# VectorE's cos product moved to the head of its step, and a reordered lead-in, in a fused attention and expert block

## The diff under test

1. In VectorE's step, by_cos (the product of part_ps and cos) comes first, ahead of high_out, add_out and low_out.
2. The first group's weights and the first expert's w1 are loaded from ScalarE's queue, at its start; the identity, cos and sin come right behind x on SyncE's queue. The constants have semaphores of their own, waited for where each is used.
3. The transposes of x's second half, the cast to its high half and its low half move from the first step of the lead-in to the second, behind the second of four expert units. Transposes run tile by tile, each waiting only for its own tile of x.
4. VectorE makes the low half of x's first half before the variances of the second. The warm-up has 17 matmuls instead of 22.

```diff
-WARM_UP = 22
+WARM_UP = 17
...
             for n in range(X_LOADS):
                 ts = slice(n * TILES // X_LOADS, (n + 1) * TILES // X_LOADS)
                 sp.dma_start(acc[:, ts, :], x_v[:, ts, :]).then_inc(x_in[n], 16)
-            load_group(0)
-            load_expert(w1_raw, w1_v, 0, w1_in)
             sp.dma_start(ident[:, :], ident_c).then_inc(ident_in, 16)
+            sp.dma_start(cos_sb[:, :], cos_t).then_inc(cos_in, 16)
+            sp.dma_start(sin_sb[:, :], sin_t).then_inc(sin_in, 16)
             sp.dma_start(rw_raw[:, :, :], rw_v).then_inc(rw_in, 16)
-            sp.dma_start(cos_sb[:, :], cos_t).then_inc(const_in, 16)
-            sp.dma_start(sin_sb[:, :], sin_t).then_inc(const_in, 16)
...
             def transpose_x(half):
 
-                pe.wait_ge(xn_done, (half + 1) * TILES // 2)
-                for k in range(KC):
-                    for t in range(TILES // 2):
+                for t in range(TILES // 2):
+                    pe.wait_ge(xn_done, half * TILES // 2 + t + 1)
+                    for k in range(KC):
                         last = nc.tensor.transpose(xt_ps[half * KC + k][:, t * P:(t + 1) * P],
                                                    xn(half * TILES // 2 + t)[:, k * P:(k + 1) * P], ident[:, :])
-                    last.then_inc(xt_mm, 1)
+                        if t == TILES // 2 - 1:
+                            last.then_inc(xt_mm, 1)
...
                 piece(pieces[1])
+                if lead_in(g) and i == 2:
+                    transpose_x(1)
                 if lead_in(g) and i == 3:
                     router()
...
-                if lead_in(g) and i == 1:
-                    transpose_x(1)
...
+            def load_first():
+
+                q0 = pack_v[:, :, 0:GROUP * P]
+                k0 = pack_v[:, :, HEADS * P:(HEADS + 1) * P]
+                v0 = pack_v[:, :, (HEADS + KV_HEADS) * P:(HEADS + KV_HEADS + 1) * P]
+                act.dma_start(wa_raw[:, :, slot_cols(K_SLOT)], k0).then_inc(wa_in, 16)
+                act.dma_start(w1_raw[:, :, :], w1_v[0]).then_inc(w1_in, 16)
+                act.dma_start(wa_raw[:, :, Q0_SLOT * P:V_SLOT * P], q0).then_inc(wa_in, 16)
+                act.dma_start(wa_raw[:, :, slot_cols(V_SLOT)], v0).then_inc(wa_in, 16)
+
+            load_first()
             deviations(0)
...
-            high_x(1)
-            act.wait_ge(const_in, 16 * 8)
+            act.wait_ge(taps_in, 32)
...
                 if units[1]:
                     high_unit(units[1])
+                if lead_in(g) and i == 2:
+                    high_x(1)
                 if units[2]:
                     tanh(units[2])
...
             moments(1)
+            low_x(0)
             variances(1)
-            low_x(0)
             normalise(1)
...
-            low_x(1)
...
+                pg, p = issued_before(g, i, 1)
+                rotated = part_exists(pg) and PARTS[p][0] != V_SLOT
+                if rotated:
+                    by_cos(pg, p)
                 _, i1, u1 = unit_at(g, i, -2)
                 if unit_exists(u1):
                     high_out(i1, u1)
...
                 if unit_exists(u1):
                     low_out(i1, u1)
-                pg, p = issued_before(g, i, 1)
-                rotated = part_exists(pg) and PARTS[p][0] != V_SLOT
-                if rotated:
-                    by_cos(pg, p)
...
                 piece(1)
+                if lead_in(g) and i == 2:
+                    low_x(1)
```

More of the change, by code:

```diff
@@ L216, in block_kernel @@
         ident_in, const_in, rw_in, wo_in, wa_in = sem("ident_in"), sem("const_in"), sem("rw_in"), sem("wo_in"), sem("wa_in")
+        cos_in, sin_in, taps_in = sem("cos_in"), sem("sin_in"), sem("taps_in")
         w1_in, w2_in, w3_in, stored = sem("w1_in"), sem("w2_in"), sem("w3_in"), sem("stored")
@@ L435, in _ @@
                 sp.dma_start(conv[:, n * 2 * KV_HEADS:(n + 1) * 2 * KV_HEADS],
-                             flat.to_broadcast([P, 2 * KV_HEADS])).then_inc(const_in, 16)
+                             flat.to_broadcast([P, 2 * KV_HEADS])).then_inc(taps_in, 16)
             sp.dma_start(own_side[:, :], window).then_inc(const_in, 16)
@@ L977, in shift_logits @@
                                         ALU.subtract).then_inc(shifted, 2)
-            dve.wait_ge(const_in, 16 * 8)
+            dve.wait_ge(taps_in, 32)
             nc.vector.tensor_scalar(conv[:, 0:2 * KV_HEADS], conv[:, 0:2 * KV_HEADS], -SCALE, None,
@@ L995, in rank_experts @@
             def rank_experts():
+                dve.wait_ge(const_in, 16 * 4)
                 ahead = before[:, :].unsqueeze(1).to_broadcast([P, TILES, EXPERTS * EXPERTS])
@@ L1054, in by_cos @@
                 wait(dve, taken, part_no(g, p) + 1)
+                if g == 0 and p == 0:
+                    dve.wait_ge(cos_in, 16)
                 if p in (2, 6):
@@ L1231, in _ @@
                 low_weights("wa", 0, slot)
-            pool.wait_ge(const_in, 16 * 8)
+            pool.wait_ge(sin_in, 16)
             def by_sin(g, p):
```

## The computation

```python
xn  = layernorm(x)                              # x: 1024 tokens x 256
qkv = xn @ W_pack                               # 16 query heads, 8 key and 8 value heads of 128
q, k = rope(q, cos, sin), rope(k, cos, sin)     # x1*c - x2*s, x2*c + x1*s
k, v = causal_conv2(k, conv_k), causal_conv2(v, conv_v)   # w0*previous + w1*own
probs = softmax(where(mask, q @ k.T / sqrt(128), min))    # window of 128 keys
attn  = (probs @ v) @ W_o
gates = normalised top 4 of softmax(xn @ router_w)        # 8 experts
h1 = silu(xn @ w1[e]);  h2 = silu(h1 @ w2[e]);  out_e = h2 @ w3[e]   # 256-512-512-256
result = x + attn + sum_e gates[:, e] * out_e
```

## Where the time went without the edit

| what | value |
|---|---|
| time, median of 3 runs | 653.34 us (651.72 to 653.7) |
| profiled execution: time, span | 652.58 us, 649.9 us |
| TensorE matmul busy | 623.6 us (96%) |
| VectorE busy | 484.6 us (75%) |
| ScalarE busy | 421.2 us (65%) |
| GpSimd busy | 478.3 us (74%) |
| granted TensorE clock, mean | 0.997 of full speed |
| chain that ended last | TensorE 79%, VectorE 8%, issue 5%, ScalarE 4%, GpSimd 1%, DMA 1% |

### Profiler output for the unedited kernel

One profiled execution on the slowest core, in us unless ns is written; L12 is line 12 of the kernel. 1 busy time (PEld: TensorE's weight loads), 2 busy tenths in 40 slices (PEclk: granted clock), 3 DMA queues, 4 the chain that ended last, 5 costly groups with the idle time before them and its releaser, 6 DMA issues.

```text
span 649.9 us, 11207 instructions
## 1 busy us (share of the span) xinstructions
PE 623.6 (96%) x3704; PEld 549.0 (84%) x3704; DVE 484.6 (75%) x906; ACT 421.2 (65%) x956; POOL 478.3 (74%) x396
## 2 busy tenths in 40 slices
PE   6899999999999999999999999999999999999986
PEld 6577888898989888898988989889888988889875
DVE  6668587886887768786778868877787867787665
ACT  4856786666767667666766667676666667666631
POOL 3585879777896868868697778968788686975642
PEclk9999999999999999999999999999999999999989
DMA  7320101002010111101111020100211000000001
GB/s 259 138 97 1 58 26 66 33 1 66 18 66 32 34 49 66 33 2 50 33 66 33 2 66 17 66 33 5 79 52 46 1 2 18 1 0 2 1 1 66
DMA packets 23192, 27.31 MB, mean 42 GB/s; under 512 B 1888, under 2 KB 16736, under 8 KB 23136
## 3 DMA queue, kind: packets, MB, share of 16 engines
q1 hardware_dynamic: 23136, 26.60, 12.1%
HBM read 25.55 MB, written 1.05 MB: 41 GB/s over the span
## 4 chain that ended last, share of the span: by engine, by line
PE 79%; DVE 8%; issue 5%; ACT 4%; POOL 1%; DMA 1%; SPq 0%; POOLq 0%; DVEq 0%; ACTq 0%
PE part_ps L519 12%; PE h_ps L615 12%; PE h_ps L617 11%; PE h_ps L616 11%; PE y_ps L642 6%; PE wo_ps L586 6%; PE h_ps L642 6%; PE o_ps L573 6%; PE s_ps L534 2%; PE s_ps L533 2%; PE s_ps L532 2%; PE pt_ps L559 2%; DVE unit_sb L1118 1%; DVE rot L1059 1%; DVE acc L1136 1%
## 5 line engine op out<-in xcount | busy, mean ns | idle before, releaser
L1118 DVE SCALAR_TENSOR_TENSOR unit_sb<-unit_sb,h_ps 128x512 f32<-128x512 f32 x128 | 87.6, 684 | 98.6 <-ACT unit_sb L833 98.6
L1272 POOL TENSOR_TENSOR h_lo<-unit_sb,h_hi 128x512 fp32r<-128x512 f32 x64 | 90.9, 1420 | 45.0 <-ACT h_hi L840 45.0
L840 ACT CAST h_hi<-unit_sb 128x512 fp32r<-128x512 f32 x128 | 79.7, 622 | 55.9 <-DVE unit_sb L1118 54.4
L615 PE MATMUL h_ps<-h_hi,w_hi 128*128 128x512 f32 x256 | 101.2, 396 | 2.5 <-POOL w_lo L1224 2.5
L1264 POOL TENSOR_TENSOR pt_lo<-pt,pt_hi 128x512 fp32r<-128x512 f32 (+1 forms) x62 | 79.7, 1285 | 30.2 <-ACT pt_hi L812 30.2
L803 ACT ACTIVATE st<-st,low 128x128 f32<-128x128 f32 x128 | 50.4, 396 | 78.4 <-DVE low L1049 78.4
L616 PE MATMUL h_ps<-h_lo,w_hi 128*128 128x512 f32 x256 | 100.2, 391 | 0.0
L617 PE MATMUL h_ps<-h_hi,w_lo 128*128 128x512 f32 x256 | 100.1, 391 | 0.0
L833 ACT ACTIVATE unit_sb<-h_ps 128x512 f32<-128x512 f32 x128 | 76.1, 595 | 36.5 <-PE h_ps L617 34.9
L1224 POOL TENSOR_TENSOR w_lo<-w_raw,w_hi 128x512 fp32r<-128x512 f32 x64 | 92.5, 1460 | 1.4 <-ACT w_hi L722 0.9
L1239 POOL TENSOR_TENSOR rot_sin<-swapped,sin_sb 128x512 f32<-128x512 f32 x48 | 62.7, 1307 | 39.5 <-ACT swapped L769 39.5
(11 more groups left out here) (157 smaller groups left out, 1909.0 us busy)
## 6 DMA issues: line engine op xcount, KB each, us to landing
w_raw<-in_L_ffn_w SPq DMA_DIRECT2D x16, 512.0 KB, 3.3
w_raw<-in_L_ffn_w SPq DMA_DIRECT2D x8, 1024.0 KB, 4.9
wa_raw<-in_L_attn_W_pack SPq DMA_DIRECT2D x16, 128.0 KB, 2.4
wa_raw<-in_L_attn_W_pack SPq DMA_DIRECT2D x8, 256.0 KB, 2.6
wo_raw<-in_L_attn_W_o SPq DMA_DIRECT2D x8, 256.0 KB, 2.6
acc<-in_L_attn_hidden SPq DMA_DIRECT2D x4, 256.0 KB, 3.4
out<-acc SPq DMA_DIRECT2D x8, 128.0 KB, 1.8
cos_sb<-in_cos SPq DMA_DIRECT2D x1, 512.0 KB, 5.6
```

The costliest lines, as they stand in the source:

```text
L615: nc.tensor.matmul(o, w_hi[:, k, cols], x_hi[:, k, toks], start=k == 0, stop=False)
L840: nc.scalar.copy(halves_of(layer)[0][:, c, :], unit_sb[:, c % 2, :]).then_inc(hhi_done, 1)
L1118: nc.vector.scalar_tensor_tensor(unit_sb[:, c % 2, :], unit_sb[:, c % 2, :], 1.0, h_ps[c % 2][:, :], ALU.add, ALU.mult).then_inc(silu_done, 1)
L1272: nc.gpsimd.tensor_tensor(lo[:, c, :], unit_sb[:, c % 2, :], hi[:, c, :].bitcast(F32), ALU.subtract).then_inc(hlo_done[0], 1)
```

## Measured

New time over old: 0.9879, so faster.

| | before | after |
|---|---|---|
| time, median | 652.88 us (651.72 to 653.7) | 645.54 us (644.46 to 645.71) |
| profiled execution: time, span | 652.58, 649.9 us | 645.54, 643.4 us |
| mean granted TensorE clock | 0.997 | 0.992 |
| chain that ended last, TensorE's share | 79% | 88% |

The ratio after to before is 0.9879, 95% interval 0.9858 to 0.9900: 7.9 us faster by the ratio, 7.3 by the medians. The time after is the middle one of three executions; a fourth, disturbed one, of 1573.08 us, is left out.

What follows compares the result with a forecast made beforehand. Outside lead-in and tail TensorE was taken to bound the kernel. From 653.3 us, 5.8 for the step's waits and 2.4 for the lead-in were subtracted, giving 645.1 us, range 642.0 to 650.0.

Steps and rivals of the forecast that it cites:

- The term of the step: VectorE's step, 57 to 600 us: cos product first wins 5.8 of TensorE's 6.3 us of waits.
- No new wait behind the later attention output: Steps: attention output's cast, addition and low half come 0.67 us later; TensorE reads them after the projection, so no new wait.
- The way to a slower kernel: Steps: later low half comes last for TensorE, 0.67 us in a third of 48 steps, 10.7 us, about 656 us; slower 0.03.
- The term of the lead-in: Lead-in: of TensorE's 4.0 us of waits for x's halves and the identity, 2.4 us are counted as won.
- Two expert units fill the wait for x's second half: Lead-in: two expert units, about 1.4 us each, fill the time until x's second half is normalised, a 1.8 us wait.
- Weights and identity start earlier, so the first transposes and casts do: Lead-in: earlier loads of weights and identity let first transposes and casts start earlier; identity wait was 0.4 us.
- this sharing: Lead-in, counted against the gain: x's loads share the transfer engines with 1 MB of weights; no separate size given.

## Looking back

### Why the prediction was right in sum, with both terms off

The prediction was 645.1 us (642.0 to 650.0), faster with a chance of 0.92; 645.5 us was measured. The ratio to before, 0.9879 (0.9858 to 0.9900), is 7.9 us of 652.9, against a forecast of 8.2 from 653.3.

**The main cause.** Most of the gain, 6.4 of 7.9 us, is the order of VectorE's step. With the cos product moved to its head and nothing else changed, the kernel took 646.3 us against 652.6, a ratio of 0.9902 (0.9880 to 0.9924). With everything in the change but that move, it took 651.9 us, 0.9981 (0.9960 to 1.0002). The two parts, 6.4 and 1.2 us, add up to the 7.9 within their intervals. TensorE bounded the steps, and its only wait there was for the bank part_ps, which the cos product frees. That product stood behind three operations on the attention output, 0.99 us, that TensorE needed only later.

**The term of the step was mis-sized: 5.8 us forecast, 7.0 in the traces.** The prediction took the idle time shown beside the waits, 6.3 us in 7 waits, and counted 5.8 us of it as won. Two things were off. Only one wait kept a remainder, 0.2 us. And the recorded idle time is less than what a stop costs: it starts at the end of the last matmul's row, but matmuls in a stream start before the row of the one ahead ends (rows of 0.28 us, starts 0.12 us apart). At one stop the distance between the starts went from 1.12 to 0.12 us, so it cost 1.00 us where 0.84 us was shown; the longest, of 1.2 us, fell to 0.2, also 1.0 us less. Seven times 1.00 us is 7.0 us, and the stretch from TensorE's last wait of the lead-in (at 56 us) to its stop at the start of the tail (at 618 us before, 612 after) shrank by 7.02 us. In the kernel with the cos product moved alone it shrank by 6.8 us (555.63 instead of 562.46), beside 6.4 us in the time (5.0 to 7.8 by the interval). The Trainium skill, "TensorE: Matmul & The Clock Gate", section "Step-by-step: what each phase is for", says that in a stream the drain of a matmul is hidden under the next one's fill while one by itself pays for it; these starts agree. Its "Perfetto Trace Analysis", section "Tensor Engine Instruction (MATMUL, LD_WEIGHTS)", says that a matmul's end in the profile is computed and not observed. Rows of 0.28 us with starts 0.12 us apart agree with that, and a stop is better measured from start to start.

**"No new wait behind the later attention output": right.** The prediction expected that the operations pushed back would not hold TensorE. The cast, addition and low half of the attention output now stand behind the cos product of 0.67 us in every step that has one. Between 57 and 600 us TensorE waits for nothing but the one remainder of 0.2 us. The way to a slower kernel, a third of the 48 steps waiting 0.67 us, did not happen in one step.

**The term of the lead-in was too large as a central value: 2.4 us forecast, 1.2 measured (from 2.6 faster to 0.1 slower).** Of its steps:

- *Two expert units fill the wait for x's second half*: held. That wait, 1.8 us, is gone from the profile.
- *Weights and identity start earlier, so the first transposes and casts do*: failed. The first transposes came at 9.40 instead of 9.79 us, but the first projection at 13.01 instead of 12.65. The four weight loads issued beside x's delayed x's second load, and the first normalised tile went from 7.06 to 8.84 us; x's loads took 5.3 us from issue to landing (median of the four), against 3.4 before. The prediction named this sharing and gave it too small a part. With the weights behind x on the same queue, the tiles came at 7.04 us again, but then ScalarE, which casts the weights ahead of x, waited for them to 10.74 us and the first projection slipped to 14.20 us; that kernel took 646.7 us. Either the normalised x or the weights come late, and both are needed for the first product.
- *The clock* was not in the sum at all. In the changed kernel's profile TensorE stood 2.5 us and again 2.3 us before its first projection, and then ran at a granted clock of 0.50 up to about 18.3 us: 12 matmuls took 5.46 us (13.01 to 18.47), where at 0.23 us each they are 2.8 us, some 2.7 us less. So in this pair of profiles the lead-in ended 0.58 us later. Between the medians the clock explains little of the missing 1.2 us, as the kernel before had it low about as often: 12 of its 17 executions beside these kernels had a mean clock of 0.995 or less, and 7 of the 10 with the new lead-in alone (the mean does not say where in the span the clock fell).

**How far the clock is settled.** The fall is not peculiar to the new lead-in: with the old lead-in and the cos product first, the profile shows the same fall to 0.66 between 10 and 20 us, after stands (idle stretches of TensorE) of 2.4 and 1.8 us. With the 22 warm-up matmuls restored the clock fell in the profile (the median was 644.5 us, no different from the changed kernel), while three of six executions had a mean of 0.997 and spans 2.2 to 2.8 us shorter than the changed kernel's at 0.992; with 36 (646.2 us), which held back the transposes to 11.6 us, it fell in the profile as well. Whether the length of the warm-up changes how often it falls stays open. In the six profiles in which it fell in the lead-in, one stand of TensorE before it was 2.05 us or longer; in the two in which it stayed there, none in the lead-in was over 1.81 us. That the stands cause the fall is only argued: none of the kernels removed them all, and executions of one kernel differ. Of ten executions of the kernel with the new lead-in alone, three had a mean clock of 0.997 and spans of 647.9 to 648.0 us, one of 0.994 a span of 649.6 us, and six one of 0.991 or 0.992 and spans of 650.0 to 651.1 us. By my estimate from these spans the fall costs 2.0 to 3.2 us when it comes. At 0.997, where the profile of the kernel before lost its clock in the tail only, two executions of that kernel had spans of 649.3 and 649.9 us; so, at like clock, the new lead-in is worth 1.3 to 2.0 us. At 0.991 or 0.992 the median spans are 651.5 us for the kernel before (four executions), 650.35 with the new lead-in alone (six) and 644.4 with the cos product alone (three): 1.1 us for the lead-in and 7.1 for the step. All this is from few executions, and what decides in a given one stays open.

That the forecast total was so near is in part luck: the two errors, 1.2 us too little for the step by the traces (0.6 by the times) and 1.2 us too much for the lead-in, cancelled.

### What to carry to other kernels

When the bounding engine's only wait is for another engine to free a bank, look at what stands ahead of the freeing instruction in that engine's queue, and put it first if the readers of the others come later; price a stop of TensorE from the start of the last matmul to the start of the next, less the usual spacing, not by the idle time. Before loads are spread over a second queue at a kernel's start, ask which load the chain needs first: beside each other they share the transfer time, and the first one needed comes later. And compare short lead-ins only between executions whose granted clock is the same, since a fall of it here cost more than the reordering gave.

### What was not expected of the hardware

The same warm-up, 44 matmul records of the same instructions on the same operands, took 8.13 us in the profile of the kernel before and 6.74 us in that of the kernel with only the cos product moved, while the granted clock reads 1.00 in both:

```profile
1.22 8.13 PE L694 MATMUL y_ps<-k_lo,k_hi 128*128 128x128 f32 x44 [1.22 <-DVE v_raw L905]
```

```profile
1.22 6.74 PE L694 MATMUL y_ps<-k_lo,k_hi 128*128 128x128 f32 x44 [1.22 <-DVE v_raw L905]
```

In the first the rate rose from 6 or 7 records a microsecond to 12 between 7 and 9 us, in the second to 11 between 4 and 6 us. So the same 44 matmuls ended 1.39 us apart in these two executions, and the stand behind them was 0.43 us in the first and 2.37 us in the second, where the wait for the identity ended 0.5 us later as well. The Trainium skill, "TensorE: Matmul & The Clock Gate", section "What's actually happening", states that the number of matmuls at the slow rate varies from run to run; these two rows agree.
